# Row-maxima scores in bf16 pairs, and the keys' projection placed ahead of the softmax denominators

**Trace summary.** How to read it: one execution, slowest core, us unless ns; L and a number is a source line. 1 busy time by engine, 2 the same in 40 slices (tenths; PEclk the granted TensorE clock), 3 DMA queues, 4 the chain that set the end, 5 groups by cost and what they waited for, 6 DMA issues and landing times. The chain is left out here.

```text
span 1315.4 us, 19972 instructions
## 1 busy us (share of the span) xinstructions
PE 1204.9 (92%) x5620; PEld 711.4 (54%) x5620; DVE 961.3 (73%) x2539; ACT 663.4 (50%) x1081; POOL 745.7 (57%) x596
## 2 busy tenths in 40 slices
PE   4779999999999999999999999999999983899791
PEld 1355446444644464446545554555464532899791
DVE  5577885988588858985897788678859856566365
ACT  3526564655555545655555455645546542444340
POOL 1025664667586757675777566766667674344241
PEclk9689999999999999999999999999999996899896
DMA  7734544555275436454555454454445515422226
GB/s 196 242 86 107 119 106 91 122 122 117 68 162 114 103 87 145 99 131 93 120 121 127 97 122 106 110 127 100 110 98 131 121 30 194 126 62 66 58 62 202
DMA packets 112386, 151.23 MB, mean 115 GB/s; under 512 B 16668, under 2 KB 56492, under 8 KB 112200
## 3 DMA queue, kind: packets, MB, share of 16 engines
q1 hardware_dynamic: 107960, 141.04, 44.9%
q0 software_dynamic: 4320, 8.92, 2.1%
HBM read 35.12 MB, written 15.08 MB: 38 GB/s over the span
## 5 line engine op out<-in xcount | busy, mean ns | idle before, releaser
L585 POOL TENSOR_TENSOR half_sum<-probs 128x1024 f32<-128x1024 f32 x128 | 304.4, 2378 | 233.1 <-ACT probs L730 225.5
L888 DVE CUSTOM_DVE_ANT_0 ps<-ps,bias_qk 128x512 f32<-128x512 f32 x512 | 349.5, 705 | 69.4 <-PE ps L1140 58.7
L730 ACT ACTIVATE probs<-ps 128x1024 f32<-128x1024 f32 x256 | 257.2, 1022 | 82.5 <-DVE ps L899 78.0
L1214 PE MATMUL ps<-probs,v_sb 128*64 128x512 f32 x1024 | 275.1, 617 | 3.9 <-DVE o_sb L915 3.9
L899 DVE TENSOR_TENSOR ps<-ps,bias_kq 128x218 f32<-128x218 f32 (+1 forms) x512 | 196.8, 436 | 100.1 <-PE ps L1197 99.8
L590 POOL TENSOR_TENSOR key_sum<-half_sum 128x512 f32<-128x512 f32 x128 | 185.8, 1452 | 54.2 <-PE ps L1234 44.7
L1140 PE MATMUL ps<-kab,qa 128*128 128x512 f32 x512 | 211.2, 452 | 1.8 <-DVE row_max L888 1.4
L1140 PEld LDWEIGHTS ps<-kab,qa 128*128 128x128 f32 x512 | 91.5, 188 | 222.5 <-DVE row_max L888 109.4
L1185 PE MATMUL ps<-qa,kab 128*128 128x512 f32 x512 | 160.7, 415 | 3.8 <-ACT probs L730 3.2
L1197 PE MATMUL ps<-qb,kab 128*128 128x512 f32 x512 | 153.8, 402 | 0.0
L1519 POOL DMA_INDIRECT y_dram<-y_sb,rows x71 | 68.0, 958 | 99.9 <-ACT y_sb L1560 99.9
(11 more groups left out here) (229 smaller groups left out, 1828.3 us busy)
## 6 DMA issues: line engine op xcount, KB each, us to landing
kab<-k_hi SPq DMA_DIRECT2D x128, 256.0 KB
qa<-q_hi SPq DMA_DIRECT2D x256, 128.0 KB
kab<-k_lo SPq DMA_DIRECT2D x128, 128.0 KB
qb<-q_lo SPq DMA_DIRECT2D x128, 128.0 KB
rows<-rows_dram SPq DMA_DIRECT2D x71, 65.0 KB
y_in<-y_dram SPq DMA_DIRECT2D x8, 512.0 KB, 4.5
bias_qk<-line_bf_dram SPq DMA_DIRECT2D x1, 3584.0 KB, 14.5
w_raw<-w SPq DMA_DIRECT2D x8, 352.0 KB, 5.6
```

Of the source, the lines that this page charges most:

```text
L585: nc.gpsimd.tensor_tensor(half_sum[:, :], pr[:, 0:2, :].rearrange("p t s -> p (t s)"), pr[:, 2:4, :].rearrange("p t s -> p (t s)"), ALU.ad ...
L730: nc.scalar.activation(probs[:, p % 2, h, kt:kt + 2, :], ST[:, kt:kt + 2, :], ACT.Exp).then_inc(p_ready, 1)
L888: nc.vector.tensor_tensor_reduce(out=MX[:, i % 2, :], in0=MX[:, i % 2, :], in1=bias_qk[:, (2 * p + h) % H, off:off + S], scale=1.0, scalar ...
L1214: ins = nc.tensor.matmul(PV[rows(h), :], v_sb[:, kt, n * DK:(n + 1) * DK], probs[:, p % 2, h, kt, :], start=kt == 0, stop=kt == NT - 1)
```

**Old kernel.**

| what | before |
|---|---|
| profiled execution, its own time | 1317.17 us |
| its span | 1315.4 us |
| TensorE busy | 1204.9 us (92%) |
| VectorE busy | 961.3 us (73%) |
| ScalarE busy | 663.4 us (50%) |
| GpSimd busy | 745.7 us (57%) |
| granted TensorE clock, mean | 0.961 |
| window 100 to 1000 us, granted clock | 1.00 |

**Task.**

```python
h = layernorm(x) * (1 + ca) + sa
q, k, v = (h @ W).reshape(b, s, H, DK) for W in (Wq, Wk, Wv)      # H = 16, DK = 64, s = 512
scores = einsum('bqhd,bkhd->bhqk', q, k) * SM_SCALE + bias        # SM_SCALE = 0.25
attn = softmax(scores)
x = x + ga * (einsum('bhqk,bkhd->bqhd', attn, v).reshape(b, s, H * DK) @ Wo)
h = layernorm(x) * (1 + cb) + sb
x = x + gb * experts(h)                                           # top 2 of 8, gate * up, down
```

**Patch.** The scores for the maxima are no longer formed from kab and qa (high and low parts, 128 rows, fp32r) but from new bf16 copies k_bf and q_bf, which ScalarE makes from the high parts. Both heads lie in one copy, head 0 on rows 0 to 63 and head 1 on rows 64 to 127, and the eight tiles are taken as four pairs of one tile for each head. The order of the slot changes on TensorE, ScalarE and VectorE. The waits for the other users of MISC move with the keys' projection. The arrays log_sum and x_res go: the logarithm is written to inv_sum, the residual input to x_in.

```diff
+        k_bf = sb("k_bf", [P, 2, S], BF16)
+        q_bf = sb("q_bf", [P, 2, S], BF16)
...
+                def rounded_keys(b, p):
+                    act.wait_ge(mx_mm, at(b, 8 * NP, 8 * (p - 1)))
+                    act.wait_ge(k_hi_ready, at(b, NP, p + 1))
+                    nc.scalar.activation(k_bf[:, p % 2, :], raw(k_hi[:, :]), ACT.Copy).then_inc(bf_ready, 1)
+                def rounded_queries(b, p):
+                    act.wait_ge(q_hi_ready, at(b, NP, p + 1))
+                    nc.scalar.activation(q_bf[:, p % 2, :], raw(q_hi[:, :]), ACT.Copy).then_inc(bf_ready, 1)
...
                 def log_sums(b, p):
-                    act.wait_ge(inv_ready, at(b, NP, p))
-                    nc.scalar.activation(log_sum[:, :], sums[:, :], ACT.Ln, scale=-1.0).then_inc(log_ready, 1)
+                    act.wait_ge(inv_refined, at(b, NP, p))
+                    nc.scalar.activation(inv_sum[:, :], sums[:, :], ACT.Ln, scale=-1.0).then_inc(log_ready, 1)
...
                 def slot(b, p, ...):                    # ScalarE
                     copy_max_row(b, p, 0)
                     copy_max_row(b, p, 1)
+                    if ahead:
+                        rounded_queries(b, p + 1)
...
+                    exponentials(b, p, 2)
+                    if project:
+                        high_keys(b, p + 2)
+                        rounded_keys(b, p + 2)
+                    exponentials(b, p, 3)
                     if outputs:
                         copy_sums(b, p - 1)
-                    exponentials(b, p, 2)
-                    if outputs:
                         log_sums(b, p - 1)
-                    if project:
-                        high_keys(b, p + 2)
-                    if outputs:
                         inverse_sums(b, p - 1)
-                    exponentials(b, p, 3)
                     if project:
                         high_queries(b, p + 2)
...
                 def row_maxima(b, p, tiles):            # VectorE
-                        h, t = i // NT, i % NT
+                        h, t = i % 2, i // 2
...
                     near_bias(b, p, 3)
-                    if ahead:
-                        row_maxima(b, p + 1, (4, 5))
                     if project:
                         low_keys(b, p + 2)
                     if ahead:
+                        row_maxima(b, p + 1, (4, 5))
+                    if ahead:
                         row_maxima(b, p + 1, (6, 7))
-                    if outputs:
-                        refine_inverse(b, p - 1)
                     if project:
                         low_queries(b, p + 2)
                     if outputs:
+                        refine_inverse(b, p - 1)
                         scale_outputs(b, p - 1)
...
                 def project_keys(b, p):                 # TensorE
                     pe.wait_ge(q_lo_ready, at(b, NP, p))
-                    pe.wait_ge(sums_copied, at(b, NP, p - 2))
+                    pe.wait_ge(sums_copied, at(b, NP, p - 3))
+                    misc_free(b, p - 3)                 # the waits for MISC that stood in denominators
...
                 def project_queries(b, p):
                     pe.wait_ge(k_lo_ready, at(b, NP, p + 1))
+                    pe.wait_ge(sums_copied, at(b, NP, p - 2))
...
                 def maxima_scores(b, p, tiles):
-                        nc.tensor.matmul(MX[:, i % 2, :], qa[:, p % 2, h, t * P:(t + 1) * P],
-                                         kab[:, p % 2, h, 0, :], start=True, stop=True).then_inc(mx_mm, 1)
+                        if i == 0:
+                            pe.wait_ge(bf_ready, at(b, 2 * NP, 2 * (p + 1)))
+                            pe.wait_ge(m_placed, at(b, H, 2 * p))
+                            if p == 2:
+                                pe.wait_ge(v_copied, at(b, 2 * NT, 2 * NT))
+                        elif h == 0:
+                            pe.wait_ge(mx_found, at(b, 8 * NP, 8 * p + i))
+                        nc.tensor.matmul(MX[:, h, :], q_bf[rows(h), p % 2, t * P:(t + 1) * P],
+                                         k_bf[rows(h), p % 2, :], start=True, stop=True).then_inc(mx_mm, 1)
...
                 def denominators(b, p, following=True):
                     pe.wait_ge(keys_summed, at(b, H, 2 * (p + 1)))
-                    pe.wait_ge(q_lo_ready, at(b, NP, p + 3 if following else NP))
+                    if following:
+                        pe.wait_ge(k_lo_ready, at(b, NP, p + 4))
+                    else:
+                        pe.wait_ge(q_lo_ready, at(b, NP, NP))
+                        misc_free(b, p)
...
                     scores_b(b, p, 1)                   # slot of TensorE
+                    if ahead:
+                        maxima_scores(b, p + 1, (0, 1))
                     if outputs:
                         weighted_values(b, p - 1, 0)
-                    if ahead:
-                        maxima_scores(b, p + 1, (0, 1))
...
                     scores_b(b, p, 2)
                     if ahead:
-                        maxima_scores(b, p + 1, (2,))
-                    if outputs:
-                        denominators(b, p - 1, project)
-                    if ahead:
-                        maxima_scores(b, p + 1, (3,))
+                        maxima_scores(b, p + 1, (2, 3))
+                    if project:
+                        project_keys(b, p + 2)
                     scores_a(b, p, 3)
                     scores_b(b, p, 3)
-                    if project:
-                        project_keys(b, p + 2)
                     if ahead:
                         maxima_scores(b, p + 1, (4, 5))
                     if outputs:
                         weighted_values(b, p - 1, 1)
-                    if ahead:
-                        maxima_scores(b, p + 1, (6,))
-                    if outputs:
+                        denominators(b, p - 1, project)
                         weighted_values(b, p - 1, 2)
                     if ahead:
-                        maxima_scores(b, p + 1, (7,))
+                        maxima_scores(b, p + 1, (6, 7))
                     if project:
                         project_queries(b, p + 2)
                     if outputs:
                         weighted_values(b, p - 1, 3)
```

More of the change, by code:

```diff
@@ L177, in attention @@
         sums = sb("sums", [P, S])
-        log_sum = sb("log_sum", [P, S])
         inv_sum = sb("inv_sum", [P, S])
@@ L183, in attention @@
         xn = sb("xn", [P, NT, D])
-        x_res = sb("x_res", [P, NT, D])
         mean_var = sb("mean_var", [P, B * NT, 2])
@@ L220, in attention @@
         flip_bf = inv_sum.bitcast(BF16)[:, 0:P]
-        stats1 = log_sum[:, 0:6 * B * NT].rearrange("p (t s) -> p t s", s=6)
+        stats1 = sums[:, 0:6 * B * NT].rearrange("p (t s) -> p t s", s=6)
         lines_bf = x_out[0:H].rearrange("p t d -> p (t d)").bitcast(BF16)[:, 0:N1]
@@ L238, in attention @@
         r_chain = sem("r_chain"); r_norm = sem("r_norm"); r_refined = sem("r_refined"); r_xt = sem("r_xt"); r_mod = sem("r_mod")
-        r_gate = sem("r_gate"); r_score = sem("r_score"); r_best = sem("r_best"); r_max = sem("r_max"); r_index = sem("r_index"); r_taken = sem("r_taken")
+        r_gate = sem("r_gate"); r_score = sem("r_score"); r_best = sem("r_best"); r_top = sem("r_top"); r_taken = sem("r_taken")
         r_back = sem("r_back"); r_ext = sem("r_ext"); r_rank = sem("r_rank"); r_place = sem("r_place")
@@ L273, in attention @@
         b_placed = stream_sem("b_placed", 64 * NP)
+        bf_ready = stream_sem("bf_ready", 2 * NP)
         mx_mm = stream_sem("mx_mm", 8 * NP)
@@ L524, in load_x @@
                     sp.wait_ge(xn_ready, at(b, 1, 0))
+                    if b >= 2:
+                        sp.wait_ge(x1_ready, at(b - 2, 1, 1))
                     sp.dma_start(x_in[:, :, :], x[bass.ds(b, 1)].rearrange("o (t p) d -> p (o t) d", p=P)
@@ L528, in load_residual @@
                 def load_residual(b):
-                    sp.wait_ge(x1_ready, at(b, 1, 0))
-                    sp.dma_start(x_res[:, :, :], x[bass.ds(b, 1)].rearrange("o (t p) d -> p (o t) d", p=P)
+                    if b + 1 < B:
+                        sp.wait_ge(xn_ready, at(b + 1, 1, 1))
+                    else:
+                        sp.wait_ge(x1_ready, at(b - 1, 1, 1))
+                    sp.dma_start(x_in[:, :, :], x[bass.ds(b, 1)].rearrange("o (t p) d -> p (o t) d", p=P)
                                  ).then_inc(xr_landed, 16)
@@ L539, in slot @@
                     place_pair(b, p + 2)
-                load_residual(0)
                 place_pair(0, 0)
@@ L553, in _ @@
                             store_x1(b)
[L554 to L560, removed]
+                            if b + 2 < B:
+                                load_x(b + 2)
+                            else:
+                                load_residual(B - 1)
+                        elif (nb, p) == (0, 4):
+                            load_residual(b)
                 for p in LAST:
@@ L565, in _ @@
```

(48 more changed lines are left out.)

**Outcome.** Change in run time: +8.5%.

The change made the kernel slower: 1431.12 us (median of 4 runs, 1430.12 to 1435.13) against 1319.36 us, a ratio of 1.0846 with a 95% interval of 1.0812 to 1.0879. That is 112 us more.

What follows compares the result with a forecast made beforehand. TensorE was taken to bound attention (busy 99.23 us of 100), with most of its saving caught by a loop through the other engines. An average 0.5 us times 62 slots, 31 us, gave 1288 us, range 1248 to 1325.

Steps and rivals of the forecast that it cites:

- the eight scores for the maxima shrink: TensorE, each slot: four bf16 couples at 0.35 us, 2.7 us down to 1.4; 80 us off if nothing else bound.
- a loop from denominators to denominators: ScalarE, GpSimd and VectorE work between denominators takes 13.5 us, so ordinary slots gain only 0 to 0.5 us.
- one term of its sum: VectorE's refinement, entered at 1.41 us in the 13.5 us from one start of the denominators to the next.
- the slots with the values' projection, the output projection and the routing have slack: Slots also holding projections or routing have slack in the loop and gain 1 us or more each.
- the two bf16 copies fall mostly into ScalarE's idle time: Two copies per slot, 0.6 us each on ScalarE, 50% busy, are mostly absorbed by its idle time.
- the strongest way to slower: Low keys and denominators in one bank chain behind VectorE stretch ordinary slots 0.3 us or more: about 1335 us; slower 0.20.

**Why the prediction was wrong.**

The prediction said 1288 us, 31 us faster; measured were 1431.12 against 1319.36 us, 8.5% slower.

**The main cause.** VectorE's refinement of the softmax inverse reads two arrays in SBUF, and such an instruction waits until the GpSimd instruction that is running has ended. Alone it takes 0.69 us. Before the change it took 1.41 us, because it came when most of GpSimd's 2.4 us sum over key tiles was over. After the change it came 0.08 us behind the start of that sum and took 2.87 us in nearly every slot, in the chain that leads to the next exponentials, while TensorE, with 1.3 us less of its own work in a slot, had to wait for them. With the change left as it is and only that sum on GpSimd held back, slot by slot, until VectorE had done its work on arrays in SBUF, the kernel took 1317.67 us, 0.998 of before: 113 us less than the change alone, which is as much as it had lost. With the sum held back behind the refinement only, it took 1377.04 us, since the sum then met the normalisation and a cast in slots 5 and 6; so the refinement is about half of it (54 us), and the rest is the same wait on other instructions and what follows from it. The comparison has one gap: the kernel before waits as well (0.72 us of its 1.41), and whether it would gain from the same waits by slot was not tried. Held back there behind the refinement alone, the sum made it 2% slower (1347.03 us), as it then met the normalisation and the cast. That it is a wait for the end of an instruction and no sharing of bandwidth is shown by the sum issued as two halves: same bytes, and the refinement fell from 2.87 to 1.76 us. The Trainium skill says so on its page "SBUF — State Buffer", section "Who interferes with whom": a VectorE instruction with two SBUF inputs contends with a GpSimd instruction that reads SBUF, and the one issued second is blocked until the first has ended; one with at most one SBUF input as a rule does not contend. The traces agree with both: VectorE instructions that take one of their two inputs from PSUM (the low keys, 0.68 us, the scaling of the output, 0.69 us) took no longer beside a running GpSimd addition. The same section names `cast` and `tensor_scalar` among those that can contend. Here the cast of 128x8 numbers went from 0.15 to 1.95 us, and the normalisation, a `tensor_scalar`, from 0.34 to 1.02 us on average, with the sum held back behind the refinement only.

**Step by step.**
- That the eight scores for the maxima shrink from 2.7 to 1.4 us of TensorE: right, though the 0.35 us for a couple was put in without a row. In the trace of after a couple holds the queue 0.32 us (542.93 to 543.25) at full clock, 1.3 us for four.
- That most of it is caught by a loop from denominators to denominators through the other engines, and an ordinary slot stays at 13.5 us: the loop is there (from 300 to 900 us the denominators wait for the low keys 21 times, 0.2 us each), and once VectorE no longer waits for GpSimd, slot 2 takes 13.11 us, against 13.52 before. The step that failed is one term of its sum: the refinement was put in at 1.41 us as if that were its own time. It was 0.69 us of work and 0.72 us of waiting, and the waiting depends on when it comes. With 2.87 us in its place the same sum gives 13.5 + 1.46 = 15.0 us; measured were 14.7 to 14.8 in most ordinary slots (slots 2 and 7).
- That the slots with the values' projection, the output projection and the routing have slack and gain 1 us or more: wrong. They lost: slots 0 and 1 went from 19.44 and 20.80 to 20.54 and 21.10 us, slots 5 and 6 from 14.55 and 14.91 to 18.03 and 18.52 us. With VectorE's waits for GpSimd removed slots 0, 4 and 5 gained 0.4 to 0.5 us, and slots 1, 3 and 6 nothing. In slots 5 and 6 normalisation and one-hot rows come right behind the stretched refinement, TensorE waits 2.1 and 2.9 us for the exponentials, and then its granted clock falls to 0.57 and 0.73 in the stretches behind (1.2 in place of 2.4 GHz for a part of them). With extra matmuls in those waits and nothing else changed the clock there stayed at 1.00 and the kernel took 1412.17 us, so the clock in these slots costs some 19 us of the 112. It follows from the waits, and is no separate cause: with the sum held back slot by slot, and no extra matmuls, slots 5 and 6 of a batch ran at 1.00 too.
- That the two bf16 copies fall mostly into ScalarE's idle time: right as far as the runs show; with them in place the kernel reached the time of before.
- That the strongest way to slower is the low keys and the denominators in one bank, with 1335 us: that was not it. With before's order put back and the bf16 pairs kept the kernel still took 1376.92 us, the refinement at 2.4 us, and TensorE waiting up to 2 us for the low queries behind it. The order decides where the wait falls, and with the shorter work of TensorE both orders let it fall badly.

With the sum held back slot by slot the change gains 2.7 us on before (interval 0.7 to 4.6), and not 31. Slots 2, 4, 5, 7 and 0 gained 0.4 to 1.1 us each, but slot 3 took 15.1 to 16.2 us against 13.56 in six of seven batches, slot 6 15.04 against 14.91, and slot 1 21.1 against 20.8. The trace shows why slot 3 stays long: in slot 2 GpSimd issues three indirect transfers of routed rows, 1.0 us each, ahead of its sum, so its next product, which the refinement reads, comes late and the refinement waits 2.1 us for it. In the one batch without these transfers slot 3 took 13.54 us. The prediction's loop has no such term; no run moved the transfers.

**What to carry to other kernels.**

A duration in a profile can hold a wait inside the instruction: compare the shortest, median and longest of one form, and where they differ, look at what GpSimd was running and when it ended. An instruction of VectorE with two inputs in SBUF, or a cast or a scaling from SBUF to SBUF, should not be placed right behind the start of a long GpSimd instruction on a critical chain; a wait on GpSimd's side that holds the long one back costs little if GpSimd has slack (52% busy after the change), but it must clear all such work behind it, or the wait only moves. Here a busy TensorE had hidden such waits, and with shorter work on it and a new order the kernel became slower; its clock fell as well behind waits of 2.1 and 2.9 us.

**What the runs showed of the hardware that had not been expected.**

- The size of the blocked instruction does not matter: with the sum held back until the next slot's first near bias, a step on 128x4 numbers took 2263 ns in place of 163 ns. What is waited for is the rest of the GpSimd instruction, and a 128x512 refinement then needs 0.54 us more, somewhat less than its 0.69 us alone.
- The wait goes both ways. GpSimd's addition of 128x512 takes 1.27 us alone and 1.60 us where it starts while the refinement is finishing (551.38 in the trace of after). So it is in 63 of the 128 such additions, before and after, and in one once the sum waits for the refinement.
- Added work made the kernel faster: 17 matmuls a batch that nothing reads, in two waits of TensorE, kept the granted clock at 1.00 where it had been 0.57 and 0.73, and took 19 us off.
